# Reordering the merges, a quantising pass and one projection at the start of a feed-forward stage

**Profiler page.** How to read it: one execution, slowest core, us unless ns; L and a number is a source line. 1 busy time by engine, 2 the same in 40 slices (tenths; PEclk the granted TensorE clock), 3 DMA queues, 4 the chain that set the end, 5 groups by cost and what they waited for, 6 DMA issues and landing times.

```text
span 654.7 us, 8364 instructions
## 1 busy us (share of the span) xinstructions
PE 550.3 (84%) x2264; PEld 383.1 (59%) x2265; DVE 527.1 (81%) x971; ACT 171.4 (26%) x407; POOL 185.3 (28%) x188
## 2 busy tenths in 40 slices
PE   1999687887787779984579999875789999999996
PEld 0788465666666667662268888633455555555552
DVE  4876859999988896555799999778999999999834
ACT  1011424444444454441200000012222222212210
POOL 0000577777777677771000000000000000000000
PEclk9999979999999999998579999976999999999999
DMA  9993435555555534441000059920001100111102
GB/s 242 237 238 86 122 102 150 156 159 155 150 153 144 136 103 123 108 108 31 0 0 0 0 130 248 268 75 1 0 0 32 32 22 10 32 32 32 31 31 64
DMA packets 33548, 61.28 MB, mean 94 GB/s; under 512 B 5103, under 2 KB 22124, under 8 KB 33522
## 3 DMA queue, kind: packets, MB, share of 16 engines
q1 hardware_dynamic: 25554, 38.85, 22.7%
q0 software_dynamic: 7968, 22.11, 12.6%
HBM read 50.20 MB, written 10.75 MB: 93 GB/s over the span
## 4 chain that ended last, share of the span: by engine, by line
PE 47%; POOL 25%; DVE 13%; issue 9%; DMA 4%; ACT 2%; SPq 1%; ACTq 0%; DVEq 0%; POOLq 0%
POOL arena L451 25%; PE psum L1361 14%; PE psum L1414 10%; PE psum L1434 8%; PE psum L1177 5%; PE psum L1394 4%; DMA arena<-xl_table,idx 3%; PE psum L1188 1%; PE psum L1403 1%; DVE arena L764 1%; DVE arena L765 1%; DVE arena L766 1%; DVE stats L1065 1%; DVE arena L756 1%; DVE q_max L753 1%
## 5 line engine op out<-in xcount | busy, mean ns | idle before, releaser
L451 POOL DMA_INDIRECT arena<-xl_table,idx x166 | 174.5, 1051 | 63.8 <-issue 50.3
L1256 PE MATMUL psum<-xr_all,onehotT 125*128 x332 | 93.2, 404 | 40.1 <-ACT onehotT L521 27.9
L1414 PE MATMUL psum<-arena 128*125 128x352 f32 x320 | 98.0, 465 | 0.8 <-ACT arena L604 0.8
L1361 PE MATMUL psum<-arena,scratch 128*125 (+1 forms) x332 | 92.1, 426 | 4.4 <-DVE arena L1012 4.4
L1256 PEld LDWEIGHTS psum<-xr_all,onehotT 125*128 125x128 f32 x332 | 57.3, 192 | 61.4 <-issue 54.2
L1262 PE MATMUL psum<-arena,slide 128*128 (+1 forms) x332 | 88.4, 386 | 1.4 <-DMA arena<-xl_table,idx 1.4
L459 POOL TENSOR_TENSOR r_y<-r_a,r_half 125x1 f32<-125x1 f32 x10 | 6.6, 658 | 290.8 <-DVE r_a L1070 290.8
L886 DVE SCALAR_TENSOR_TENSOR msg<-psum,att_row 128x512 f32<-128x512 f32 x83 | 56.3, 678 | 35.0 <-PE psum L1262 34.8
L1414 PEld LDWEIGHTS psum<-arena 128*125 128x125 f32 x320 | 60.8, 190 | 38.7 <-issue 6.8
L1262 PEld LDWEIGHTS psum<-arena,slide 128*128 128x128 f32 x332 | 63.3, 192 | 13.1 <-DMA arena<-xl_table,idx 2.6
L1361 PEld LDWEIGHTS psum<-arena,scratch 128*125 128x125 f32 x332 | 50.2, 192 | 18.6 <-issue 6.1
(11 more groups left out here) (222 smaller groups left out, 677.9 us busy)
## 6 DMA issues: line engine op xcount, KB each, us to landing
arena<-xT SPq DMA_DIRECT2D x5, 1000.0 KB, 18.3
arena<-x SPq DMA_DIRECT2D x5, 896.0 KB
arena<-x SPq DMA_DIRECT2D x1, 4480.0 KB
out<-arena SPq DMA_DIRECT2D x10, 448.0 KB
arena<-gu_table SPq DMA_DIRECT2D x1, 2816.0 KB, 38.1
arena<-xl_table,idx POOLq DMA_INDIRECT x166, 2.8
arena<-f_gu SPq DMA_DIRECT2D x5, 512.0 KB, 4.6
gu_table<-arena SPq DMA_DIRECT2D x5, 512.0 KB, 3.9
```

The lines of the kernel that those rows point to most:

```text
L451: nc.gpsimd.indirect_dma_start(out=gathered[:, s, :], out_offset=None, in_=xl_table[:, :], in_offset=bass.IndirectOffsetOnAxis(ap=idx[:, s ...
L1256: mm(bank[2 + 2 * slot + u][:, 0:ROW], onehotT[:, slot, u, :], xr_all[0:BN, bass.ds(columns[u], ROW)], start=True, stop=False)
L1361: mm(sums_all[:, bass.ds(columns[u], HID)], wide_onehot[:, slot, u, :], part(arena[:, :], ROW)[:, 0:HID], start=False, stop=True, skip_gro ...
L1414: last = mm(bank[5 + half][0:BN, 0:INTER], xqT[:, k, :], gu_sb[:, k, half * INTER:(half + 1) * INTER], start=(k == 0), stop=(k == KC - 1))
```

**Timings so far.**

| | us |
|---|---|
| median of 3 runs | 656.47 (656.33 to 657.33) |
| the profiled execution, its own time | 656.53 |
| its span | 654.7 |
| TensorE busy | 550.3 (84%) |
| VectorE busy | 527.1 (81%) |
| ScalarE busy | 171.4 (26%) |

**Task.**

```python
# attention layer: x normalised, projected down to 256 (4 heads of 64)
p = jnp.exp(e - m[dst])
denom = jax.ops.segment_sum(p, dst, num_segments=n)
alpha = p / (denom[dst] + 1e-16)
out = jax.ops.segment_sum(alpha[..., None] * xl[src], dst, num_segments=n)
return out.reshape(n, HID) @ W_up
# feed-forward: fp4_linear quantises its input and its weights in blocks of 16
gate = fp4_linear(x, w_gate)
y = fp4_linear(x, w_up)
h = jax.nn.silu(gate) * y
return fp4_linear(h, w_down)
# the whole
x = x + gnn(layernorm(x))
x = x + ffn(layernorm(x))
```

**Modification.** VectorE: the merge of pair 2 moves ahead of block 0's first residual; the merge of pair 3 is split, its first operation between the two halves of block 0, its second in front of block 0's normaliser, its third where the whole merge stood; the merge of pair 4 moves behind `quantise_x(1)`, which leaves the loop. ScalarE: `below_x(0)` moves ahead of the copies of blocks 3 and 4. TensorE: block 3 is projected up in both halves right behind block 0's gate product, into banks 3 and 0 instead of bank 4 twice, and the waits follow that.

```diff
-UP_BANKS = ((5, 0), (6, 1), (5, 0)) + ((4, 4),) * (NB - 3)
+UP_BANKS = ((5, 0), (6, 1), (5, 0), (3, 0)) + ((4, 4),) * (NB - 4)
...
             normalise(0)
-            for b in range(2, 5):
-                attended_out(b)
+            attended_out(2)
             below_x(0)
+            attended_out(3)
+            attended_out(4)
             xqT_out(0)
...
+            def attend(n):
+                add_self(n)
+                add_sums(n)
+                divide_sums(n)
...
             attend(0)
             attend(1)
+            attend(2)
             dve.wait_ge(x_back, 32)
             first_residual(0, 0)
             half_statistics(0, 0)
+            add_self(3)
             first_residual(0, 1)
             half_statistics(0, 1)
             variance(0)
-            attend(2)
+            add_sums(3)
             normaliser(0)
             first_residual(1, 0)
             first_residual(1, 1)
...
             variance(1)
-            attend(3)
+            divide_sums(3)
+            half_statistics(2, 0)
             normaliser(1)
-            half_statistics(2, 0)
             half_statistics(2, 1)
             variance(2)
+            quantise_x(1)
+            normaliser(2)
             attend(4)
-            normaliser(2)
             for b in range(NB):
-                if b + 1 < NB:
+                if b and b + 1 < NB:
                     quantise_x(b + 1)
...
                 gate_up(b)
                 if b == 0:
-                    pe.wait_ge(attended_ready, 5)
+                    pe.wait_ge(attended_ready, 4)
                     project_up(3, 0)
+                    pe.wait_ge(x1_ready, 6)
+                    project_up(3, 1)
                 else:
                     turn_hq(b - 1)
-                if b + 3 < NB:
+                if b and b + 3 < NB:
                     pe.wait_ge(x1_ready, 2 * (b + 3) + 1)
                     project_up(b + 3, 1)
...
                     if b == 1:
-                        pe.wait_ge(x1_ready, 6)
+                        pe.wait_ge(x1_ready, 8)
                     down(b - 1)
                 if b + 4 < NB:
-                    pe.wait_ge(x1_ready, 2 * (b + 3) + 2)
+                    if b == 0:
+                        pe.wait_ge(attended_ready, 5)
+                    else:
+                        pe.wait_ge(x1_ready, 2 * (b + 3) + 2)
                     project_up(b + 4, 0)
```

More of the change, by code:

```diff
@@ L1045, in per_head_of, with add_self @@
                 return rows.rearrange("p b (h d) -> p b h d", h=H)
-            def attend(n):
+            def add_self(n):
                 two = slice(2 * n, 2 * n + 2)
@@ L1051, in attend, with add_sums, divide_sums @@
                                              own_p[:, two, :].unsqueeze(3).broadcast_to([BN, 2, H, D]), ALU.mult))
+            def add_sums(n):
+                two = slice(2 * n, 2 * n + 2)
                 link(nc.vector.tensor_tensor(merged[:, two, :], merged[:, two, :],
                                              bank[n][0:BN, :].rearrange("p (b f) -> p b f", b=2), ALU.add))
+            def divide_sums(n):
+                two = slice(2 * n, 2 * n + 2)
                 nc.vector.tensor_tensor(per_head_of(merged[:, two, :]), per_head_of(merged[:, two, :]),
```

**Forecast.** VectorE was taken to set the pace up to the residual releasing TensorE's projection at 490.06: 4.65 us saved, about 3.8 left, less 1.7 for low clock, so -2.1 us; predicted 654.0 us, between 652.2 and 655.3.

**After the run.** The kernel needs nearly the same time, 0.48% less.

| | before | after |
|---|---|---|
| median, us | 656.40 (655.34 to 659.12, 8 runs) | 653.56 (652.26 to 654.80, 8 runs) |
| ratio | | 0.9952, 95% interval 0.9935 to 0.9969 |
| profiled execution, its own time | 656.53 | 653.40 |
| its span | 654.7 | 651.3 |

The change is 2.8 us faster by the medians and 3.4 us by the two spans.

A forecast was written before the change was run, and what follows sets the result against it.

The forecast's parts named there:

- VectorE sets the pace up to the first residual of block 4: Head of feed-forward: VectorE's gains up to the residual releasing TensorE's projection at 490.06 move the end; nothing later does.
- the savings add on VectorE: VectorE before block 4's residual: merges filling idle time and the removed ScalarE wait sum to 4.65 us.
- 2.1 + 0.7 + 1.86: VectorE's savings: merge of pair 2, one operation of pair 3, and the quantising pass's wait for ScalarE; given as 4.65 us.
- The size of the merges' part: VectorE's idle 3.10 us takes pair 2's merge, 2.1 us; the 1.22 us wait takes one operation of pair 3, 0.7 us.
- small waits: On VectorE ahead of block 4's residual: remaining small waits take some 0.2 us off the saving.
- the 0.6 us: Block 1's second residual on VectorE still waits for its projection, an estimated 0.6 us the removed merge used to cover.
- The clock's cost: TensorE's projection after block 1's early gate product: an idle 2 to 4 us ahead slows it, costing 1.7 us once.
- VectorE's saving: At the residual that released TensorE's projection at 490.06: about 3.8 us left of 4.65 us.
- the low clock could last through the whole down projection: TensorE's projection and down projection stay slow, adding about 1.7 + 5.2 us, giving 659.6 us; slower had chance 0.03.
- The swap on ScalarE: VectorE's quantising pass: its 1.86 us wait for ScalarE goes once that pass is served ahead of two copies.

**Why the prediction was right, and which of its terms were off.**

The prediction was 654.0 us with a range from 652.2 to 655.3; measured were 653.56 us. Main cause of the outcome: VectorE's merges of pairs 2 and 3 now run in gaps in which it was idle, and TensorE's first projection ends sooner with them. With these moves alone the kernel took 652.78 us against 656.53 us: 3.75 us less, no less than the whole change (2.8 us). The other two parts about cancel. Serving ScalarE's pass ahead of two copies (the swap) brings 1.9 us on VectorE; projecting block 3 in one piece costs 1.7 us by TensorE's low clock and 0.4 us on VectorE.

- **That VectorE sets the pace up to the first residual of block 4 (the addition that releases the block's second projection), and TensorE from there on: right.** Counted from the first merge, that residual started 64.19 us in before and 58.92 us in after. VectorE's idle waits up to there were 3.10 + 1.22 + 1.86 + 0.66 = 6.84 us before and 0.60 + 0.17 + 0.27 + 0.66 = 1.70 us after; their difference of 5.14 us is the move of 5.27 us but for a tenth. Behind it TensorE goes on with 19.45 us for each block (19.46 before), and the span ends 154.9 us after the start of block 2's gate product before as after. It does not hold in every variant: with the swap alone, and with swap and merges, TensorE, late by a low clock, started that projection without a wait.
- **That the savings add on VectorE: right for merges and swap.** The swap alone moved the residual by 1.94 us (forecast 1.86), the merges alone by 3.70 us, both by 5.66 us. The one-piece projection alone moved it by 0.14 us; all three moved it by 5.27 us, 0.4 us less than two. 0.27 us of that is a wait for ScalarE which the change itself makes, as block 1's quantising pass now starts too soon for it. (The forecast's own terms, 2.1 + 0.7 + 1.86, make 4.66 us and not 4.65, which changes nothing.)
- **The size of the merges' part: too small, and this is the step that failed.** The forecast let them save 2.1 + 0.7 us less 0.6 us for a projection of block 1 that VectorE would have to wait for, and less 0.2 us for small waits: 2.0 us. Measured: 3.70 us. The projections were taken to end when they did before. The first one took 5.28 instead of 6.48 us, 1.2 us less, and with that block 1's projection was ready in time and most of the 0.6 us fell away too. So about 2.0 of the 3.70 us are idle time filled as forecast, and 1.7 us projections that ended sooner; this split is an estimate from the sum. The first projection took 5.26, 5.28, 5.27 and 4.98 us in the four traces with the merges moved and 6.48, 6.53, 6.32 and 6.32 us in the four without. The median with the merges alone, 3.75 us lower where 2.0 us were forecast, fits with that being so in the usual execution. That moving the merges brings 3.75 us is shown by the run with them alone; by what way they shorten the first projection is open.
- **The clock's cost: right in its mechanism; that the size was hit is partly luck.** Projecting block 3 in one piece lets block 1's gate product start early, so that TensorE's wait for VectorE, forecast at 2 to 4 us and measured at 4.01 us, lies directly ahead of the projection on which everything behind depends. The stretch from there to block 2's gate product took 11.44 us at a mean clock of 0.85 against 9.76 us at 1.00, 1.68 us more; forecast were 1.7 us. But the forecast put them all into the four-record projection (3.66 against 1.98 us), and that took 2.49 us; the rest fell on the turns and the down projection behind it. Behind the same wait of 4.01 us the kernel with the one-piece projection alone lost 2.6 us. With the wait filled by four useless products the stretch was 9.76 us again and the kernel took 651.13 us. So adding work to TensorE made it faster, and the one-piece projection brings nothing by itself: alone it took 657.47 us against 656.54 us.
- **Why the sum was nearly right all the same:** VectorE's saving was forecast at 3.8 us and came to 5.27 us, the clock's cost as forecast; 5.27 - 1.68 = 3.59 us at block 2's gate product, 3.4 us in the span and 2.8 us in the medians. The forecast of 2.1 to 3.8 us with a lean to the lower end held, but two of its terms were off, the first projection and the 0.6 us, and both to the same side. With the measured terms it would have been 656.4 - 3.6 = 652.8 us; that the median came out nearer to the forecast than the trace did is luck.
- **That the low clock could last through the whole down projection and turn the gain into a loss: did not happen.** The down projection, from 489.32 on, took 5.52 us against 5.32 us: the granted clock rose between 489.50 and 489.75.
- **The swap on ScalarE pays little at the end.** Alone it gave 655.01 us against 656.54 us. Its 1.9 us on VectorE are seen in the trace with the merges too, but there it gave 653.28 us against 652.78 us without it, no difference that these runs can tell. In the trace with merges and swap TensorE no longer waited for VectorE ahead of block 4's second projection; it was itself late by the low clock behind a wait of 3.04 us (a projection of 3.49 us against 1.98 us). There a part of what VectorE saved was paid back by the slower TensorE.

**What to carry to other kernels.**

Work that a later block needs can be put in the pacing engine's waits for nothing, and most of the gain can be read from the idle times of that engine's rows; what it can't show is whether the waits that are left end sooner afterwards, as here. The other engines' changes count only by what they do to those waits. An engine that starts early and then has to wait can be worse off than one that starts late: look where the wait moves, because the work right behind it can run at half clock (a projection of 3.78 instead of 1.98 us here). Where such a wait can't be removed, a few products whose results nobody reads can keep the clock up; here they took the kernel from 653.56 to 651.13 us.

**What the runs showed of the hardware.**

- In windows of a quarter of a microsecond, TensorE's granted clock in this stage was 1.00 or 0.50 in all but those in which it changed, so 2.4 or 1.2 GHz. The length of a wait alone did not decide whether it fell. TensorE's waits of 2 us and more between block 0's gate product and block 2's, in order of length and without the filled wait's kernel (usual times are 1.98 us for a projection, 9.63 us for a gate product):

| wait, us | kernel | work behind it, us | clock |
|---|---|---|---|
| 2.05 | changed | gate product 9.73 | held |
| 2.31 | swap and one-piece projection | projection 3.30 | fell |
| 2.74 | swap and one-piece projection | gate product 11.42 | fell |
| 2.85 | swap alone | projection 1.98 | held |
| 2.89 | one-piece projection alone | gate product 9.73 | held |
| 3.03 | merges alone | projection 1.98 | held |
| 3.03 | swap alone | projection 3.78 | fell |
| 3.04 | merges and swap | projection 3.49 | fell |
| 3.85 | before | projection 3.66 | fell |
| 4.01 | changed | projection 2.49 | fell |
| 4.01 | one-piece projection alone | projection 3.78 | fell |

For the three of 3.03 and 3.04 us what came before differed: the projection ahead had itself waited 0.92 us where the clock then held, and 2.85 and 1.90 us where it fell. Whether such earlier idle time decides or the moment does is not shown, with one trace for each kernel. So a cost in clock of this kind is no constant of a wait's length.
- The Trainium skill, TensorE: Matmul & The Clock Gate, in the section on the HAM clock gate, says that the gate is seen in two states, at 1.2 and 2.4 GHz; the windows here agree. It also says there that the gate's monitoring window runs freely, so that the moment of a change varies from run to run. No run here shows that, and it would allow for the two traces with 3.03 us.
- The first projection, behind the same wait of 4.5 us in every trace, was 1.0 to 1.5 us shorter in the four kernels in which VectorE was at work beside it. Windows of 9 us around it, before and after, show it in the granted clock:

```profile
427.00:436.00 9.00, 7.55 (x13) 3.31 (x14) 4.54 (x8) 0.76 (x2) 0.00 (x0) 0.62 0.26 77
```

```profile
427.00:436.00 9.00, 7.38 (x16) 3.33 (x17) 8.09 (x15) 0.76 (x2) 0.00 (x0) 0.81 0.41 133
```

VectorE is busy 8.09 instead of 4.54 us, and the mean clock is 0.81 instead of 0.62. Yet the turn ahead of the projection, with no difference in VectorE's work up to it, was already faster in the second kind (0.41 to 0.51 us against 0.64 to 0.65 us), so the VectorE work alone does not explain it. The clock had fallen sooner in the first kind: 1.1 to 1.5 us ahead of the projection's start in the four traces without the moved merges, 0.2 to 0.8 us in the four with them (before at about 427.35 for a start at 428.54, after at about 428.28 for one at 428.48). Both moments lie ahead of the first operation in which VectorE's lists differ (429.42 after), so a fall at another moment is a rival to VectorE's work as the reason. A kernel with other work on VectorE in that place was not tried, and the cause stays open.
